# Causal masking moved from TensorE to VectorE and GpSimd, and projection squares moved from GpSimd to ScalarE, in a two-layer network on one Trainium2 core

**Profile.** One profiled execution on the slowest core, in us unless ns is written; L12 is line 12 of the kernel. 1 busy time (PEld: TensorE's weight loads), 2 busy tenths in 40 slices (PEclk: granted clock), 3 DMA queues, 4 the chain that ended last, 5 costly groups with the idle time before them and its releaser, 6 DMA issues. The chain is left out here.

```text
span 7919.1 us, 109602 instructions
## 1 busy us (share of the span) xinstructions
PE 6293.9 (79%) x35306; PEld 3908.5 (49%) x35306; DVE 4116.9 (52%) x7330; ACT 3144.3 (40%) x6113; POOL 1022.8 (13%) x935
## 2 busy tenths in 40 slices
PE   7777389999978886888888867777747888888876
PEld 4444233333344454445444433333326888888865
DVE  3333576666711111222222268787867777777731
ACT  2222057777732221111111144444435566665631
POOL 0000000000024333000000022222210111111110
PEclk8888689999989998999899988888867888888888
DMA  2122122222223333000100022222233333333334
GB/s 80 68 73 69 40 62 59 59 59 57 48 62 71 63 69 78 32 32 32 47 32 32 24 94 85 89 86 89 85 82 111 115 119 109 115 119 119 109 116 138
DMA packets 683865, 599.76 MB, mean 76 GB/s; under 512 B 264400, under 2 KB 564048, under 8 KB 674656
## 3 DMA queue, kind: packets, MB, share of 16 engines
q1 hardware_dynamic: 644448, 509.31, 21.0%
q0 software_dynamic: 38400, 83.91, 4.5%
q10 hardware_dynamic: 512, 0.53, 0.0%
HBM read 362.79 MB, written 230.82 MB: 75 GB/s over the span
## 5 line engine op out<-in xcount | busy, mean ns | idle before, releaser
L708 DVE TENSOR_REDUCE c_mx<-c_p 128x1 f32<-128x512 f32 (+3 forms) x1216 | 757.3, 659 | 342.1 <-PE c_p L576 177.0
L1407 DVE SCALAR_TENSOR_TENSOR g_y<-g_raw,g_taps,g_y 128x512 f32<-128x512 f32 x960 | 828.5, 929 | 15.7 <-DVEq L1406 7.0
L682 ACT ACTIVATE c_pr<-c_p 128x512 f32<-128x512 f32 (+1 forms) x1216 | 662.9, 577 | 323.6 <-PE c_p L590 201.3
L1308 PE MATMUL g_pP<-g_xT,g_wp 128*128 128x512 f32 x1280 | 638.9, 647 | 20.8 <-DMA g_norm_w<-norm_w 19.0
L574 PE MATMUL c_p<-c_ks,c_qs 96*128 96x512 bf16 (+3 forms) x1536 | 491.7, 342 | 102.1 <-DMA c_ks<-queries_keys 48.2
L590 PE MATMUL c_p<-c_qs,c_ks 120*128 120x512 bf16 (+3 forms) x1536 | 472.2, 331 | 45.1 <-ACT c_pr L682 43.0
L1308 PEld LDWEIGHTS g_pP<-g_xT,g_wp 128*128 128x128 f32 x1280 | 258.3, 208 | 373.0 <-issue 309.4
L1268 POOL TENSOR_TENSOR g_sq<-g_z 128x512 f32<-128x512 f32 x256 | 314.7, 1229 | 944.0 <-ACT g_z L1341 943.7
L574 PEld LDWEIGHTS c_p<-c_ks,c_qs 96*128 96x128 bf16 x1536 | 149.9, 98 | 466.7 <-DVE c_mx L708 290.1
L1760 PE MATMUL j_pS<-j_S,j_kq 128*128 128x64 f32 x1024 | 194.4, 369 | 228.6 <-DVE j_S L2047 227.8
L886 DVE TENSOR_TENSOR e_hid<-e_pU,e_gel 128x512 f32<-128x512 f32 x128 | 88.5, 692 | 528.7 <-PE e_pU L848 396.2
(11 more groups left out here) (312 smaller groups left out, 12776.9 us busy)
## 6 DMA issues: line engine op xcount, KB each, us to landing
delta_keys_queries<-g_z SPq DMA_DIRECT2D x256, 256.0 KB, 2.3
j_kq<-delta_keys_queries SPq DMA_DIRECT2D x64, 1024.0 KB
j_kf<-delta_keys_queries SPq DMA_DIRECT2D x66, 512.0 KB, 4.5
j_al<-alpha SPq DMA_DIRECT2D x66, 512.0 KB, 4.7
queries_keys<-a_parts SPq DMA_DIRECT2D x64, 384.0 KB, 2.4
delta_values<-g_vn SPq DMA_DIRECT2D x16, 1024.0 KB, 4.3
silu_gate<-g_gate_w SPq DMA_DIRECT2D x16, 1024.0 KB, 6.3
j_v<-delta_values SPq DMA_DIRECT2D x64, 256.0 KB
```

The source lines that it names most:

```text
L682: act.activation(pr[:, u % RING, 0:nh * width], p2[:, u % 3, 0:nh * width], AF.Exp).then_inc(exp_done, 1)
L708: dve.tensor_reduce(mx[:, h:h + nh, q, c // W], p1[:, turns1[u] % 2, 0:nh * width].rearrange("p (j n) -> p j n", j=nh), AX.X, ALU.max).the ...
L1308: mm = pe.matmul(pP[:, m % 2], wp[:, k, m, :], xT[:, s, k, :], start=k == 0, stop=k == K2 - 1)
L1407: dve.scalar_tensor_tensor(y[:, m % 4], raw[:, m % 4, tap:C + tap], taps[:, m, tap:tap + 1], y[:, m % 4], ALU.mult, ALU.add).then_inc(tile ...
```

**Starting point.**

| what | value |
|---|---|
| time, median of 3 | 7920.14 us |
| the profiled execution: its own time, its span | 7920.61 us, 7919.1 us |
| attention, first to last maximum (L708) | 996.8 to 2179.4 us |
| attention, 1400 to 1600 us: busy TensorE, VectorE, ScalarE, GpSimd | 183.40, 136.75, 146.13, 0.00 us of 200 |
| projection, 5000 to 5200 us: the same | 148.70, 168.91, 98.25, 55.55 us of 200 |
| granted TensorE clock in these two stretches | 0.99, 0.83 of full speed |
| projection, 4700 to 5500 us: VectorE idle until ScalarE's y (L1360) | 63.3 us and 55.8 us |
| a Silu of a tile on ScalarE (L1341), mean of 320 | 628 ns |
| a 128x8 tensor_scalar on GpSimd (L1739), mean of 64 | 239 ns |

**Reference program.**

```python
# layer 0: 16 heads of 16 features
scores = jnp.einsum('bhki,bhqi->bhkq', k, q) / math.sqrt(HS)
mask = jnp.arange(n)[:, None] <= jnp.arange(n)[None, :]
scores = jnp.where(mask, scores, jnp.float32(-10000.0))
prob = jax.nn.softmax(scores, axis=2)                # over the keys
combined = jnp.einsum('bhkq,bhkl->bhql', prob, v)
...
# layer 1: 8 heads, keys and queries of 128 features
q = causal_depthwise_conv4_silu(x @ Wq, conv_q)      # the same for k and v
n = jnp.sqrt(jnp.sum(q * q, axis=-1, keepdims=True))
q = q / jnp.maximum(n, 1e-6)                         # the same for k
```

**Patch.** In attention the two mask products are gone. For a diagonal unit VectorE replaces one reduction for all its heads by one `tensor_tensor_reduce` per head, which adds a mask held in SBUF and takes the maximum; it also writes the masked scores to SBUF. The exponentials of a diagonal unit are written unmasked; GpSimd caps the diagonal 128 columns at 2 and multiplies them by 0 or 1 in place, and `weigh` waits for that. LAG goes from 3 to 4. In the projection, the squares go from GpSimd's `tensor_tensor` to a ScalarE `Square` one step after the tile's Silu, and TensorE sums four squares one tile later.

```diff
-    LAG = 3
+    LAG = 4
+    cuts = [u for u, (k, c, width, h, nh) in enumerate(units2) if c == k * P]
+    NM = len(cuts)
...
# scores1 and scores2 on TensorE
-                    mm = pe.matmul(o, qs[...], ks[...], start=True, stop=not diagonal)
-                    if diagonal:
-                        mm = pe.matmul(o[:, width - P:width], identb, mask1, start=False, stop=True)
+                    mm = pe.matmul(o, qs[...], ks[...], start=True, stop=True)
...
-                    mm = pe.matmul(o, ks[...], qs[...], start=True, stop=c != k * P)
-                    if c == k * P:
-                        mm = pe.matmul(o[:, 0:P], identb, mask2, start=False, stop=True)
+                    mm = pe.matmul(o, ks[...], qs[...], start=True, stop=True)
...
# weigh
-                pe.wait_ge(exp_done, m * NU + ends[i] + 1)
+                if c == k * P:
+                    pe.wait_ge(cut_done, m * NM + sum(u <= ends[i] for u in cuts))
+                else:
+                    pe.wait_ge(exp_done, m * NU + ends[i] + 1)
...
# GpSimd, for each group
+                for u in cuts:
+                        pool.wait_ge(exp_done, m * NU + u + 1)
+                        part = pr[:, u % RING, 0:nh * width].rearrange("p (j n) -> p j n", j=nh)[:, :, 0:P]
+                        after(pool, pool_step, pool.tensor_scalar(part, part, 2.0, None, ALU.min))
+                        pool.tensor_tensor(part, part, kept[:].unsqueeze(1).to_broadcast([P, nh, P]), ALU.mult).then_inc(cut_done, 1)
...
# VectorE, piece_maxima
+                if c + width == (q + 1) * P:
+                    for j in range(nh):
+                        part = slice(j * width, (j + 1) * width)
+                        mm = dve.tensor_tensor_reduce(masked[:, bank, part], p1[:, bank, part], below[:, W - width:W], 1.0, -3e38, ALU.add, ALU.max,
+                                                      mx[:, h + j, q, c // W:c // W + 1])
+                    mm.then_inc(s1_used, 1)
+                else:
+                    dve.tensor_reduce(...).then_inc(s1_used, 1)
...
# projection: GpSimd, TensorE, ScalarE
-                    for m in range(MQK):
-                        pool.wait_ge(z_ready, this(n, M, m + 1))
-                        pool.wait_ge(summed, this(n, MQK, (m - 8) // 4 * 4 + 4))
-                        pool.tensor_tensor(sq[:, m % 8], z[:, m % 4], z[:, m % 4], ALU.mult).then_inc(squared, 1)
...
-                        if m >= 7 and m % 4 == 3:
-                            sums(pe, n, m - 7)
+                        if m >= 8 and m % 4 == 0:
+                            sums(pe, n, m - 8)
...
+                    sums(pe, n, MQK - 4)
...
+            def square(act, n, m):
+                act.wait_ge(z_ready, this(n, M, m + 1))
+                act.wait_ge(summed, this(n, MQK, (m - 8) // 4 * 4 + 4))
+                act.activation(sq[:, m % 8], z[:, m % 4], AF.Square).then_inc(squared, 1)
...
                         if m >= 3:
                             silu(act, n, m - 3)
+                        if 4 <= m < MQK + 4:
+                            square(act, n, m - 4)
```

More of the change, by code:

```diff
@@ L435, in attend @@
         consts = sb("consts", [P, 3 + NB, P])
-        constsb = sb("constsb", [P, 3, P], BF16)
-        identb, mask1, mask2 = constsb[:, 0], constsb[:, 1], constsb[:, 2]
+        identb = sb("identb", [P, P], BF16)
+        below = sb("below", [P, W])
+        kept = sb("kept", [P, P])
+        masked = sb("masked", [P, 2, W])
         ident = consts[:, 0]
@@ L458, in attend @@
         f_made, on_ready, dve_step, begun = sem("f_made"), sem("on_ready"), sem("dve_step"), sem("begun")
+        cut_done, kept_ready, pool_begun, begun_dve, pool_step = sem("cut_done"), sem("kept_ready"), sem("pool_begun"), sem("begun_dve"), sem("pool_step")
         block = ctx.enter_context(nc.Block())
@@ L565, in scores1 @@
                 q, c, width, h, nh = units1[i]
-                diagonal = c + width == (q + 1) * P
                 if i == 0:
@@ L573, in scores1 @@
                     o = out[:, j * width:(j + 1) * width]
-                    mm = pe.matmul(o, qs[0:R, e, h + j, q * P:(q + 1) * P], ks[0:R, e, h + j, c:c + width], start=True, stop=not diagonal)
-                    if diagonal:
-                        mm = pe.matmul(o[:, width - P:width], identb, mask1, start=False, stop=True)
+                    mm = pe.matmul(o, qs[0:R, e, h + j, q * P:(q + 1) * P], ks[0:R, e, h + j, c:c + width], start=True, stop=True)
                 mm.then_inc(s1_made, 1)
@@ L589, in scores2 @@
                     o = out[:, j * width:(j + 1) * width]
-                    mm = pe.matmul(o, ks[0:R2, g, h + j, k * P:(k + 1) * P], qs[0:R2, g, h + j, c:c + width], start=True, stop=c != k * P)
-                    if c == k * P:
-                        mm = pe.matmul(o[:, 0:P], identb, mask2, start=False, stop=True)
+                    mm = pe.matmul(o, ks[0:R2, g, h + j, k * P:(k + 1) * P], qs[0:R2, g, h + j, c:c + width], start=True, stop=True)
                 mm.then_inc(s2_made, 1)
@@ L647, in step @@
                         for j in range(HT):
-                            mm = pe.transpose(pM[R:R2, j * P:(j + 1) * P], mp[:, j].rearrange("p a t -> p (a t)"), identb, tile_position=(0, R))
+                            mm = pe.transpose(pM[R:R2, j * P:(j + 1) * P], mp[:, j].rearrange("p a t -> p (a t)"), identb[:], tile_position=(0, R))
                         mm.then_inc(max_turned, 1)
@@ L691, in _, with step @@
             copy_sums(groups - 1, 1)
+        @block.gpsimd
+        def _(pool):
+            pool.wait_ge(consts_in, 64)
+            pool.tensor_scalar(kept[:], consts[:, 2], 0.0, None, ALU.is_ge).then_inc(kept_ready, 1)
+            pool.wait_ge(kept_ready, 1)
+            def step(b, g, prev):
+                m = number(b, g)
+                for u in cuts:
+                    if valid(b, g, 0):
+                        k, c, width, h, nh = units2[u]
+                        pool.wait_ge(exp_done, m * NU + u + 1)
+                        pool.sem_inc(pool_begun, 1)
+                        part = pr[:, u % RING, 0:nh * width].rearrange("p (j n) -> p j n", j=nh)[:, :, 0:P]
+                        after(pool, pool_step, pool.tensor_scalar(part, part, 2.0, None, ALU.min))
+                        pool.tensor_tensor(part, part, kept[:].unsqueeze(1).to_broadcast([P, nh, P]), ALU.mult).then_inc(cut_done, 1)
+            periods(pool, step)
         @block.vector
@@ L699, in _ @@
             dve.wait_ge(consts_in, 64)
-            dve.tensor_copy(constsb[:], consts[:, 0:3]).then_inc(consts_ready, 1)
+            dve.memset(below[:, 0:W - P], 0.0)
+            dve.tensor_copy(below[:, W - P:W], consts[:, 1])
+            dve.tensor_copy(identb[:], ident).then_inc(consts_ready, 1)
+            dve.wait_ge(consts_ready, 1)
             def piece_maxima(m, u, b, g):
@@ L707, in piece_maxima @@
                 dve.wait_ge(s1_made, found(m, u))
-                dve.tensor_reduce(mx[:, h:h + nh, q, c // W], p1[:, turns1[u] % 2, 0:nh * width].rearrange("p (j n) -> p j n", j=nh),
-                                  AX.X, ALU.max).then_inc(s1_used, 1)
+                bank = turns1[u] % 2
+                if c + width == (q + 1) * P:
+                    dve.sem_inc(begun_dve, 1)
+                    for j in range(nh):
[4 more added lines that the diff above has]
+                else:
+                    dve.tensor_reduce(mx[:, h:h + nh, q, c // W], p1[:, bank, 0:nh * width].rearrange("p (j n) -> p j n", j=nh),
+                                      AX.X, ALU.max).then_inc(s1_used, 1)
             def group_maxima(m):
@@ L1258, in _ @@
         def _(pool):
-            pool.sem_inc(squared, MQK)
             with pool.Fori(0, B) as b:
@@ L1329, in _ @@
         def _(act):
-            for q, per in ((p_copied, M), (z_ready, M), (v_copied, MV), (g_silu, T), (ab_ready, 1), (nsq_ready, 1), (sums_copied, 1)):
+            for q, per in ((p_copied, M), (z_ready, M), (v_copied, MV), (g_silu, T), (ab_ready, 1), (nsq_ready, 1), (sums_copied, 1), (squared, MQK)):
                 act.sem_inc(q, per)
```

**Effect.** Run time went up by 3.0%.

The changed kernel took 8157.98 us (median of four runs, 8150.48 to 8159.4) beside 7920.25 us before: a ratio of 1.0296, 95% interval 1.0278 to 1.0314. It is slower by 238 us. The profiled execution's span went from 7919.1 to 8155.9 us.

The account below looks back on a forecast made before the run. VectorE, busy 84%, was taken to pace the projection; in attention neither TensorE nor VectorE was saturated, each waiting on the other. Sum: 7920 - 130 (projection) + 50 (attention) = 7840 us, range 7710 to 7970.

Parts of the forecast that it names:

- GpSimd's clearing: Attention: GpSimd's cuts, about 1 us per 128 columns, just keep up with the units and may hold `weigh` now and then.
- the 50 us that it expected attention to lose: Attention, net of mask products dropped and VectorE's added work: about 50 us slower.
- VectorE's add-and-maximum per head: Attention: more instructions and result writes on VectorE, some 5 us per group, 150 us, over half on the path.
- dropping TensorE's mask products: Attention: 2048 mask products leave, issued some 0.06 us apart; 120 us of TensorE time goes, about half on the path.
- each square on GpSimd holds VectorE up by 0.8 us: Projection: each GpSimd square delays VectorE's multiply-adds by about 0.8 us; six alone would take about 4.05 us.
- some 130 us of 205: Projection: without 256 GpSimd squares VectorE loses up to 205 us of work, some 130 us of it won as time.
- those foreseen: Projection: ScalarE gains 161 us of squares, its load per tile nears VectorE's, so the two wait for each other.
- the strongest way to a slower kernel: Attention: tensor_tensor_reduce costs 0.3 us more or GpSimd's cuts fall behind; loses 250 us, kernel about 8040 us; slower 0.22.

**Why the prediction was wrong.**

The change made the kernel slower by 238 us, 7920 to 8158, because GpSimd cannot clear the diagonal blocks as fast as attention produces them. With the clearing alone taken away, and the mask product that it replaced put back, the kernel took 7859 us and attention 1312 us in place of 1608: 296 us of the 362 that attention lost.

**The step that failed.** The prediction gave GpSimd's clearing about 1 us per 128 columns, said that it just keeps up with the units and may hold the product with the values now and then, and named no price for that among the 50 us that it expected attention to lose. The price was right: for one block a cap of 524 ns, some 0.18 us until the second operation starts, and a product of 455 ns. The comparison was wrong. A group has 32 diagonal blocks of 128 columns, so about 32 us of clearing (measured: 1006 us for 32 groups, 31.5 us each), and that does fit into a group's 37 us (the 1182.6 us from the first to the last maximum, by 32). But the diagonal units aren't spread over the group: the last 11 of one group and the first 11 of the next follow one another, and these 22 of a group's 38 units went by in about 37 x 22 / 38 = 21 us (in the trace of before, 21.6 us from the start of the first one's exponential to that of the unit after them, the median of 31 bursts). GpSimd took 31.5 us for them without a break and then rested 15.6 us. The product with the values is issued only four units after its piece, so the lag was soon used up; TensorE, which works in order, stood at that product, and the maxima and exponentials with it. A group came to 31.5 + 15.6 = 47 us. With one of the two operations left out the clearing took 12.6 us per group, the waits of that product's weight loads for GpSimd fell from 280 to 36 us, and attention took 1303 us. So the length of the work decided, not the extra hop through another engine.

TensorE's granted clock fell too. The changed kernel in a stretch with stops, in the next one, and in the whole stage (us; busy us of TensorE's products, its weight loads, VectorE, ScalarE and GpSimd, with counts; granted clock, DMA share, GB/s):

```profile
1520.00:1528.00 8.00, 4.66 (x36) 1.60 (x32) 3.92 (x12) 3.59 (x8) 7.08 (x10) 0.96 0.19 68
1528.00:1534.00 6.00, 4.88 (x20) 1.94 (x19) 2.21 (x4) 1.67 (x4) 5.08 (x11) 0.50 0.17 65
...
996.00:2604.00 1608.00, 1197.93 (x6532) 377.79 (x6530) 870.68 (x2849) 883.57 (x1539) 872.51 (x1418) 0.82 0.19 45
```

In the stretch with stops TensorE's products were busy 4.66 of 8 us, and in the 6 us after it the clock was 0.50, the lower of its two levels (1.2 GHz against 2.4). The mean over the stage was 0.82, against 0.96 before. How much of the 296 us that adds was not separated; an estimate needs no clock for most of it: a burst of 31.5 us in place of 21.6 is 10 us more, 317 us for 32 groups. And with the old maxima back, clearing kept, the clock of the stage was 0.86 and attention as long as at 0.82 (1606 against 1608 us). The fifth busy column explains why an average misleads: GpSimd is busy 873 us of 1608, an engine at 54%, and yet it is the one that sets the end.

**What the prediction left out.** Issuing the product with the values four units after its piece in place of three has no price in the prediction. It costs 38 us: with the clearing and VectorE's new form both undone, attention took 1285 us with four and 1247 us with three. By what path it costs them stays open.

**The mis-sized term.** VectorE's add-and-maximum per head was put at some 5 us per group, 150 us in all, over half of it on the path, against half of 120 us won by dropping TensorE's mask products. Together with the removal of its mask product it cost 27 us (1312 against 1285 us of attention, without the clearing), and with the clearing in place nothing that one run shows: putting the old maxima back changed attention from 1608 to 1606 us. Its result read was 83 ns, close to the 0.1 us supposed. The other mask product's removal was not measured alone: with the clearing by one operation in its place attention was 9 us shorter. Undone one after the other, the clearing and the new maxima (each with its mask product back) and the longer lag give back 296 + 27 + 38 = 361 of the 362 us.

**What was right.** The prediction said that each square on GpSimd holds VectorE up by 0.8 us, that six multiply-adds alone take 4.05 us, and that some 130 us of 205 are won in the projection. Six take 4.06 us; the stage went from 1283.5 to 1160.8 us, 122.7 us. Lengths of one multiply-add (minimum, median and maximum in ns, first and last start), before and changed:

```profile
L1407 DVE SCALAR_TENSOR_TENSOR g_y<-g_raw,g_taps,g_y x960: 734/746/1617, 4584.6 to 5841.3; 128x512 f32<-128x512 f32 x192
```

```profile
L1448 DVE SCALAR_TENSOR_TENSOR g_y<-g_raw,g_taps,g_y x960: 739/746/753, 4946.8 to 6080.9; 128x512 f32<-128x512 f32 x192
```

The median is the same; the long ones, up to 1617 ns, are gone with the squares on GpSimd. In the kernel before, 590 of the 960 don't overlap a square, and none of these took more than 753 ns; all longer ones overlap one. The Trainium skill's page "SBUF — State Buffer", section "Who interferes with whom", states that a VectorE instruction with two SBUF inputs contends with a GpSimd instruction that reads SBUF; the trace agrees, with 1617 ns beside a square and at most 753 ns without. VectorE's multiply-adds fell by 178 us (828.5 to 650.3 busy), 0.7 us for each square; all its work in the stage fell by 196 us (1033.9 to 837.4), near the 205 foreseen. The 74 us that didn't come back as time are waits of VectorE. Some are those foreseen: its idle until ScalarE's `y`, the first term of the convolution, was 199 us before (102.0 and 97.2) and 229 us after (132.7 and 96.2), with 161 us of squares now on ScalarE, as estimated. Some 50 us more (29.6 to 79.2) the profile puts down to VectorE's own queue; what lies behind them was not traced.

Moving the squares alone, with attention left as it was, gave 7797 us, 0.9848 of before: that half was worth 119 us, and the other half lost three times as much. The prediction did name the falling behind of GpSimd, or a dearer form of the maxima, as the strongest way to a slower kernel, with a loss of 250 us in attention and 8040 us in all; measured are 362 and 8158 us, 296 of the loss by the clearing.

**What to carry to other kernels.**

Compare an engine's work with the time in which its inputs come, not with the mean period: work that fits on average still stalls an in-order consumer when it comes in a burst that is longer than the lag covers. Whether a still longer lag would have covered this burst was not tried. Work taken from an engine that isn't alone on the path (here TensorE's mask products, estimated at 120 us) showed no gain above 9 us in any run, while the new engine in the chain cost about what it was slower by. Time the two halves of a joint change apart: here one won 119 us and hid under the other's loss.

**What the runs showed of the hardware.**

GpSimd's `tensor_scalar` with one input was slower than its two-input `tensor_tensor`: 524, 844 and 1484 ns against 455, 727 and 1262 ns for 128, 256 and 512 fp32 columns. An estimate from these rows: 2.5 ns per column ((1484 - 524) / 384) against 2.1 ns. These times stayed put beside VectorE's maxima, which read PSUM and at most one SBUF tensor: the `tensor_scalar` of 128 columns took 519 to 532 ns. The second of two dependent operations on GpSimd, joined by a semaphore, started 0.18 us after the first had ended (128.5 us for 697 of them). VectorE's `tensor_tensor_reduce` of 512 columns took the 689 ns of the plain reduction, and 83 ns more for reading its result.
